# Three stationaries per chunk, with the high and low weight halves streamed as one operand

### What is the reference?

```python
dt = softplus(zxbcdt[..., D_INNER + CONV_DIM:] + dt_bias)          # step sizes: 12 columns of u @ in_proj_w.T
v = (x @ Wv).reshape(b, s, H, D).transpose(0, 2, 1, 3)             # values: 192 columns
...
return out @ Wo + bo                                               # output projection: 192 columns
scores = jnp.einsum('bsd,de->bse', x, gate_w) + gate_b             # gate scores: 4 columns
```

### What does the change do?

A new helper, `three`, streams the high and the low weights of a block together, as one moving operand of twice the width, into two neighbouring stretches of a bank; the third matmul adds to the first stretch. VectorE then adds the two stretches. For values this drain goes from ScalarE to VectorE, in two operations per chunk. For the output projection the bias matmul comes last, and the first addition of chunk c is issued ahead of the second of chunk c-1.

```diff
-        add(("v", c), c % 2, "act")
+        add(("v", c), c % 2, "dve")
...
-                        v.tensor_tensor(vv, bank(("dt",))[:, 0:CH * NH].rearrange("p (c h) -> p c h", c=CH),
-                                        dt_bias[:].unsqueeze(1).to_broadcast([P, CH, NH]), ALU.add).then_inc(S["drained_dve"], 1)
+                        ps = bank(("dt",))[:, 0:2 * CH * NH].rearrange("p (c k h) -> p c k h", c=CH, k=2)
+                        link(v.tensor_tensor(vv, ps[:, :, 0], dt_bias[:].unsqueeze(1).to_broadcast([P, CH, NH]), ALU.add))
+                        v.tensor_tensor(vv, ps[:, :, 1], vv, ALU.add).then_inc(S["drained_dve"], 1)
...
                 for j in range(HALVES):
                     stack(0, j)
+                for c in range(CH):
+                    dve.wait_ge(S["filled"], full(it, ("v", c)))
+                    ps = bank(("v", c))
+                    v.tensor_copy(v_tok[:, c, :], ps[:, 0:C_MODEL]).then_inc(S["v_part"], 1)
+                    dve.wait_ge(S["v_part"], at(it, "v_part", c + 1))
+                    v.tensor_tensor(v_tok[:, c, :], ps[:, C_MODEL:2 * C_MODEL], v_tok[:, c, :], ALU.add).then_inc(S["drained_dve"], 1)
                 maxima(0)
...
+                def finish_t2(c):
+
+                    dve.wait_ge(S["t2_part"], at(it, "t2_part", c + 1))
+                    v.tensor_tensor(t2[:, c, :], bank(("t2", c))[:, C_MODEL:2 * C_MODEL], t2[:, c, :], ALU.add).then_inc(S["drained_dve"], 1)
 
                 for c in range(CH):
                     dve.wait_ge(S["filled"], full(it, ("t2", c)))
-                    v.tensor_tensor(t2[:, c, :], bank(("t2", c))[:, 0:C_MODEL], x1[:, c, :], ALU.add).then_inc(S["drained_dve"], 1)
+                    ps = bank(("t2", c))
+                    v.tensor_tensor(t2[:, c, :], ps[:, 0:C_MODEL], x1[:, c, :], ALU.add).then_inc(S["t2_part"], 1)
+                    if c > 0:
+                        finish_t2(c - 1)
+                finish_t2(CH - 1)
...
-                for c in range(CH):
-                    out_of(("v", c), v_tok[:, c, :], bank(("v", c))[:, 0:C_MODEL])
...
+            def three(dst, weight, act_in, stop=True):
+
+                n = dst.shape[1] // 2
+                both = dst.rearrange("p (k n) -> p k n", k=2)
+                mm(both, act_in(A_HI), weight(slice(0, 2)), start=True, stop=False)
+                mm(dst[:, 0:n], act_in(C_LO), weight(0), start=False, stop=False)
+                return mm(both, act_in(B_MIX), weight(slice(2, 4)), start=False, stop=stop)
...
-                    five(bank(("v", c))[:, 0:C_MODEL], lambda w: w_qkv[:, w, 2 * C_MODEL:3 * C_MODEL],
-                         lambda a: qkv_in[:, a, tok(c)], False).then_inc(S["filled"], 1)
+                    three(bank(("v", c))[:, 0:2 * C_MODEL], lambda w: w_qkv[:, w, 2 * C_MODEL:3 * C_MODEL],
+                          lambda a: qkv_in[:, a, tok(c)]).then_inc(S["filled"], 1)
...
-                    mm(ps, bias_pick[:, 0:1].to_broadcast([64, P]), bias_rows[:], start=True, stop=False)
-                    five(ps, lambda w: w_o[:, w, :], lambda a: qkv_in[:, a, tok(c)], False, start=False).then_inc(S["filled"], 1)
+                    three(ps, lambda w: w_o[:, w, :], lambda a: qkv_in[:, a, tok(c)], stop=False)
+                    mm(ps[:, 0:C_MODEL], bias_pick[:, 0:1].to_broadcast([64, P]), bias_rows[:], start=False, stop=True).then_inc(S["filled"], 1)
```

More of the change, by code:

```diff
@@ L142 @@
 RANK = {n: i for who in ORDER for i, n in enumerate(ORDER[who])}
-DVE_STEPS = 110
+DVE_STEPS = 112
 UNITS = HALVES * EXPERTS * HT
@@ L276, in hybrid_block @@
                "gn_stats": 1, "gn_sq": 1, "gn_root": 1, "xn_ready": 1, "xhi_ready": 1, "xhat_ready": 1,
-               "dt_neg": 1, "dt_exp": 1, "dt_one": 1, "dt_log": 1, "da_ready": 1, "pad_zero": 1,
+               "v_part": CH, "t2_part": CH, "dt_neg": 1, "dt_exp": 1, "dt_one": 1, "dt_log": 1, "da_ready": 1, "pad_zero": 1,
                "conv_done": CONV_TILES, "silu_done": CONV_TILES, "ramp_ready": CH, "rep_ready": CH, "sbd_ready": 1 + (CH - 1) * HPG,
@@ L708, in front @@
                 col = ln_t[:, 0, :]
-                v.tensor_tensor(lgt, bank(("gate",))[:, 0:CH * EXPERTS].rearrange("p (c e) -> p c e", c=CH),
-                                gate_b[:].unsqueeze(1).to_broadcast([P, CH, EXPERTS]), ALU.add).then_inc(S["drained_dve"], 1)
+                ps = bank(("gate",))[:, 0:2 * CH * EXPERTS].rearrange("p (c k e) -> p c k e", c=CH, k=2)
+                link(v.tensor_tensor(lgt, ps[:, :, 0], gate_b[:].unsqueeze(1).to_broadcast([P, CH, EXPERTS]), ALU.add))
+                v.tensor_tensor(lgt, ps[:, :, 1], lgt, ALU.add).then_inc(S["drained_dve"], 1)
                 dve.wait_ge(reader(("gate",)), read(it, ("gate",)))
@@ L1071, in front @@
                         for c in range(CH):
-                            last = five(bank(("dt",))[:, c * NH:(c + 1) * NH], lambda w: w_in[:, w, W_DT:W_ALL],
-                                        lambda a: x_hat[:, a, tok(c)], False)
+                            last = three(bank(("dt",))[:, 2 * c * NH:2 * (c + 1) * NH], lambda w: w_in[:, w, W_DT:W_ALL],
+                                         lambda a: x_hat[:, a, tok(c)])
                         last.then_inc(S["filled"], 1)
@@ L1258, in front @@
                     pe.wait_ge(reader(("split2", c // CPH, 1)), read(it, ("split2", c // CPH, 1)))
-                    ps = bank(("t2", c))[:, 0:C_MODEL]
+                    ps = bank(("t2", c))[:, 0:2 * C_MODEL]
                     pe.wait_ge(reader(before(("t2", c))), freed(it, ("t2", c)))
-                    mm(ps, bias_pick[:, 0:1].to_broadcast([64, P]), bias_rows[:], start=True, stop=False)
-                    five(ps, lambda w: w_o[:, w, :], lambda a: qkv_in[:, a, tok(c)], False, start=False).then_inc(S["filled"], 1)
+                    three(ps, lambda w: w_o[:, w, :], lambda a: qkv_in[:, a, tok(c)], stop=False)
+                    mm(ps[:, 0:C_MODEL], bias_pick[:, 0:1].to_broadcast([64, P]), bias_rows[:], start=False, stop=True).then_inc(S["filled"], 1)
                 split("split3", "t2n_ready")
@@ L1267, in front @@
                 for c in range(CH):
-                    last = five(bank(("gate",))[:, c * EXPERTS:(c + 1) * EXPERTS], lambda w: w_gate[:, w, :],
-                                lambda a: ffn_in[:, a, tok(c)], False)
+                    last = three(bank(("gate",))[:, 2 * c * EXPERTS:2 * (c + 1) * EXPERTS], lambda w: w_gate[:, w, :],
+                                 lambda a: ffn_in[:, a, tok(c)])
                 last.then_inc(S["filled"], 1)
```

### What did one profiled run look like?

The page is one execution under the profiler, slowest core; times in us unless marked ns, Lnnn a source line. Parts: engine busy times, 40 slices in busy tenths (PEclk is TensorE's granted clock), DMA queues, the critical chain, the costliest instruction groups (busy, mean ns, idle before and its releaser), DMA issues.

```text
span 7634.2 us, 118241 instructions
## 1 busy us (share of the span) xinstructions
PE 6667.1 (87%) x39968; PEld 4840.5 (63%) x39968; DVE 3753.3 (49%) x8287; ACT 3280.4 (43%) x5414; POOL 1472.6 (19%) x1572
## 2 busy tenths in 40 slices
PE   4789889898898988989889898988989889898898
PEld 3456656666666665666666666666666666666567
DVE  6455363553636445364453645536455363544631
ACT  2334435344453444434444353443534435344453
POOL 1012122211222111121121221212221122211123
PEclk9779889798897988989888897988979889798898
DMA  1000000000000000000000000000000000000000
GB/s 48 5 6 7 9 5 3 9 7 9 5 6 6 7 9 5 11 5 3 9 5 11 5 3 9 7 9 5 3 9 7 9 5 3 9 7 9 5 5 5
DMA packets 21693, 58.74 MB, mean 8 GB/s; under 512 B 4538, under 2 KB 5380, under 8 KB 20996
## 3 DMA queue, kind: packets, MB, share of 16 engines
q1 hardware_dynamic: 20996, 50.05, 2.2%
HBM read 37.46 MB, written 12.58 MB: 7 GB/s over the span
## 4 chain that ended last, share of the span: by engine, by line
PE 61%; DVE 18%; issue 11%; POOL 6%; ACT 3%; DMA 0%; DVEq 0%; POOLq 0%; SPq 0%; ACTq 0%
DVE xs L566 9%; PE front_ps L985 8%; PE h_ps L985 6%; PE y_ps L1009 6%; PE front_ps L1203 6%; POOL h_lo L753 6%; PE front_ps L1033 5%; PE front_ps L1125 5%; PE h_ps L1174 3%; PE front_ps L1187 3%; PE front_ps L1216 3%; PE front_ps L1106 2%; PE front_ps L1143 2%; PE front_ps L1109 2%; PE y_ps L1006 2%
## 5 line engine op out<-in xcount | busy, mean ns | idle before, releaser
L753 POOL TENSOR_TENSOR h_lo<-h_raw,h_hi 128x512 fp32r<-128x512 f32 x768 | 1023.8, 1341 | 4430.6 <-ACT h_hi L838 4430.6
L1009 PE MATMUL y_ps<-w,h_hi 128*128 128x192 f32 x6144 | 1171.6, 289 | 106.7 <-POOL h_lo L753 106.3
L985 PE MATMUL h_ps<-ffn_in,w 128*128 128x512 f32 x3840 | 1133.9, 435 | 108.3 <-ACT h_hi L838 66.7
L1009 PEld LDWEIGHTS y_ps<-w,h_hi 128*128 128x128 f32 x6144 | 996.3, 197 | 227.1 <-POOL h_lo L753 137.0
L837 ACT ACTIVATE h_raw<-h_ps,b 128x512 f32<-128x512 f32 x768 | 528.3, 688 | 1062.2 <-PE y_ps L1009 863.6
L985 PEld LDWEIGHTS h_ps<-ffn_in,w 128*128 128x128 f32 x3840 | 755.5, 209 | 299.6 <-ACT h_hi L838 89.5
L1009 PE MATMUL y_ps<-w,h_lo 128*128 128x192 f32 x3072 | 860.2, 280 | 0.0
L661 DVE TENSOR_REDUCE mx<-h_ps 128x1 f32<-128x512 f32 (+3 forms) x1152 | 590.0, 552 | 397.3 <-PE h_ps L1174 286.3
L848 ACT ACTIVATE probs<-front_ps 128x512 f32<-128x512 f32 (+3 forms) x1152 | 505.1, 488 | 539.9 <-PE front_ps L1190 346.7
L566 DVE SCALAR_TENSOR_TENSOR xs<-x_pad,conv_w,xs 128x1024 f32<-128x1024 f32 x512 | 726.8, 1419 | 18.3
L455 DVE SCALAR_TENSOR_TENSOR t<-y_ps,gates,t 128x192 f32<-128x192 f32 x512 | 178.1, 410 | 1076.7 <-PE y_ps L1009 1076.7
(11 more groups left out here) (202 smaller groups left out, 10328.2 us busy)
## 6 DMA issues: line engine op xcount, KB each, us to landing
x_raw<-x_dram SPq DMA_DIRECT2D x16, 512.0 KB, 4.2
x_raw<-x_dram SPq DMA_DIRECT2D x32, 256.0 KB, 5.1
x_res<-x_dram SPq DMA_DIRECT2D x16, 512.0 KB, 4.0
out_dram<-h_raw SPq DMA_DIRECT2D x32, 256.0 KB, 2.0
x_res<-x_dram SPq DMA_DIRECT2D x16, 256.0 KB, 4.6
out_dram<-h_raw SPq DMA_DIRECT2D x32, 128.0 KB, 2.3
w_raw<-w_dram SPq DMA_DIRECT2D x4, 768.0 KB, 4.7
w_raw<-w_dram SPq DMA_DIRECT2D x4, 576.0 KB, 3.9
```

The lines of the kernel that those rows point to most:

```text
L753: p.tensor_tensor(h_lo[:, u % 2, :], h_raw[:, u % 2, :], h_hi[:, u % 2, :].bitcast(F32), ALU.subtract).then_inc(S["h_lo_ready"], 1)
L985: last = mm(dst, l, r, start=start and i == 0, stop=stop and i == 4)
L1009: last = mm(ps, hb[:, u % 2, tok(c)], w_2[:, ww, col, :], start=False, stop=ht == HT - 1 and i == 2, skip_group_check=True)
```

### How long did it take before?

| | |
|---|---|
| time, median of 3 runs | 7635.32 us (7622.31 to 7635.86) |
| profiled execution, its own time | 7636.13 us |
| its span | 7634.2 us |
| PE busy | 6667.1 us (87%) |
| DVE busy | 3753.3 us (49%) |
| ACT busy | 3280.4 us (43%) |
| granted TensorE clock, whole span | 0.874 of full speed |
| granted clock at 3456 to 3460, 3460 to 3467, 3467 to 3480 (first queries and keys, values, maxima) | 0.50, 0.80, 0.61 |
| granted clock at 3222 to 3241 (output projection) and 3250 to 3262 (gate scores) | 0.50, 0.50 |
| granted clock at 3300 to 3305 (step sizes) | 1.00 |
| step sizes: 40 matmuls of 128x12, from 3300.19 | 4.52 us |

### What was expected?

TensorE is busy 87% of the span, but the change acts mostly where engines take turns. Terms sum to +4.9 us an image, 78 us in all, leaned a little lower to 7705 us; range 7650 to 7745 us.

### Did it help?

New time over old: 1.0139, so slower.

| | before | after |
|---|---|---|
| time, median | 7631.26 us (7622.31 to 7635.86, 4 runs) | 7737.0 us (7726.41 to 7743.49, 4 runs) |
| ratio to before | | 1.0139, 95% interval 1.0121 to 1.0156 |
| profiled execution, its span | 7634.2 us | 7724.3 us |
| PE busy | 6667.1 us | 6560.6 us |
| DVE busy | 3753.3 us | 3894.2 us |

What follows compares the result with a forecast made beforehand.

Steps and rivals of the forecast that it cites:

- the sum: Per-image total over values, output projection, gate scores and step sizes: 6.6 + 1.3 - 3.2 + 0.2 = +4.9 us, 78 in all.
- Values: Drain on VectorE behind the stacks: 0.75 to 0.95 us a chunk with two banks, maxima start 6.6 us later.
- TensorE has nothing else there.: At the delayed row maxima behind the values: TensorE has no other work during the 6.6 us.
- Output projection: Second add queued behind the next chunk's first; fill and drain no longer overlap, about 2.1 us a chunk, 1.3 us lost.
- Gate scores: 40 matmuls in 8.6 us with VectorE idle behind them; 16 fewer save 3.4 us, less 0.2 for the second add.
- Step sizes: 16 short matmuls, 1.7 us of TensorE, while VectorE runs the convolution and reads the result long after; counted +0.2 us.
- Some of the delay may be taken up behind it.: Behind the values: part of the delay may be absorbed, so the forecast leans a little lower, to 7705 us.
- The strongest way to the other side: Expert matmuls absorb the values' delay, projection overlaps (-3.4); gates and projection leave about 7540 us; chance of faster 0.07.

### Why was the prediction right, and where its sizes were off?

The main cause of the slowdown is the drain of the values (the product that makes v from the normalised tokens). It moved from ScalarE, which did it beside VectorE's work on queries and keys, to VectorE, behind that work and ahead of the row maxima that the attention behind them waits for. The stretch from the first queries-and-keys operation to the first maximum grew from 6.76 to 14.01 us in each of 16 images and the maxima by 0.59: 7.84 us an image, 125 us in all. With the values alone put back the stretch was 6.76 us again, and the kernel took 7651.2 us in place of 7737.0. With the drain moved and the five matmuls kept, the stretch was 13.26 us: the move brings 6.5 of the 7.25 us, and the wider matmuls with their second operation the rest. The second cause is the output projection, 3.23 us an image. Against the two stand 3.41 us an image gained at the gate scores and 1.91 between the group norm's statistics and the first convolution.

The forecast was 7705 us, from 78 us in the sum and a little leaned off it; measured were 7737 us against 7631. The direction and the main cause were foreseen. That the time still lay under the upper bound of 7745 us is in part luck: a gain of some 29 us that no term of the sum held came to its aid, and without it the time would have been about 7766 us (an estimate from the stretch told below). Step by step:

- **Values: maxima 6.6 us later, with two banks in turn and refills at the lower clock.** Right in mechanism, 0.65 us too small. TensorE stood 4.70 us, then the drains took 7.7 us from the first copy to the first maximum. The mis-sized term is the pace with two banks: 0.75 to 0.95 us a chunk were forecast (eight of them are 6.0 to 7.6, not to 7.4), and 2.07 us for two chunks measured. VectorE's two operations were even cheaper than forecast, 0.66 us where they ran without a wait. But a refill, put at about 1.0 us, took 1.23 at a clock of 0.50 and begins only when the bank is free, so VectorE waited 0.66 us once and 0.46 twice. With four banks the waits fell away and 2.4 us an image with them.
- **"TensorE has nothing else there."** Right, and it has a consequence that the sum lacked: after standing, TensorE had a granted clock of 0.50 through the maxima, where it was 0.62 to 0.64 before in the 15 images of the loop. They took 9.17 us in place of 8.59, 9 us in all. Over all six kernels profiled here, the maxima took 9.17 us wherever their clock was 0.50, 8.57 to 8.59 at 0.62 to 0.65, 8.26 to 8.33 at 0.69 to 0.71 and 7.98 to 8.00 at 0.82 to 0.86, whatever else the kernel had changed.
- **Output projection: a chunk 2.1 us instead of 1.77, 1.3 us lost.** The mechanism, fill and drain no longer overlapping, is what was seen, with TensorE idle 0.71 us a chunk. The size was off. Six chunks at 0.33 us more would already have been 2.0 us, so the 1.3 does not follow from the forecast's own numbers. Measured, a chunk took 2.39 us at the lower clock and the stretch grew by 3.23 us an image (2.9 with the 0.35 that its start moved ahead), 46 us in place of 21. The mis-sized term is TensorE's own: estimated at 1.35 us, 1.71 measured. The estimate charged the matmuls with 0.32, 0.24 and 0.32 us; the rows have 0.48, 0.16 and 0.51. The matmul behind the bias matmul and the one ahead of it were both slower than forecast, also with four banks, where TensorE did not stand between chunks; among the values, which have no bias, the first distance was 0.32 where TensorE had not stood. And where fill and drain take turns the bias matmul counts with its full 0.56 us up to the addition, not with the 0.46 to the next matmul. With four banks in turn, the chunk took 1.61 us at the same clock, the stretch 11.9 us in place of 16.7 to 17.0, and 12.6 before the change: the bank wait alone undid what the projection could have given. That kernel took 7629.4 us, 108 us less, of which about 45 came with a higher clock in 10 of its images.
- **Gate scores: 16 matmuls fewer, 3.4 us saved, 0.2 for the second addition.** Measured 3.41 saved, and 0.15 lost from the first addition to the next image's statistics. The matmuls of 4 and of 8 columns both start 0.21 us apart, so the columns do not set the pace and the wider operand is free. That the load of the stationary operand sets it is an inference. The Trainium skill says, in "TensorE: Matmul & The Clock Gate", section "LDWEIGHTS (loading the stationary operand)", that the load takes the number of columns of the weights divided by 1.2, in ns: an estimate of 107 for 128 columns. The step sizes' 40 matmuls before the change agree at the full clock (4.52 us in all, their starts 110 ns apart); at a clock of 0.50 the gate's start 214 ns apart, twice the figure.
- **Step sizes: 1.7 us of TensorE off the path, +0.2.** The stretch changed by -0.05 us: off the path, as said.
- **Missing from the sum: ScalarE's idle time where one image turns into the next.** It fell from 6.2 to 4.1 us between the exponential of the gates and the first Gelu, 2.1 us an image in 15 images. TensorE's wait for that Gelu's output fell from 3.9 to 1.9 us, and the stretch up to the first convolution became 1.91 us shorter, 29 us in 15 images. In the images with the same clock over that stretch, 0.70 to 0.71, it took 28.8 to 29.4 us before and 26.4 to 26.9 after. With the values put back both were long again. Without this gain the forecast would have been further off.
- **"Some of the delay may be taken up behind it."** This step was wrong in its direction: nothing of note was taken up behind the values (from the first head's last shift to the low halves ahead of the projection 213.92 us against 214.24), and the lower clock added to the delay.

The strongest way to the other side named a delay absorbed by the expert matmuls and a projection that overlaps, at about 7540 us. The delay was not absorbed. The projection overlapped only when it had four banks, and the kernel then stood level with the one before, at 1.0003 (0.9987 to 1.002), with the values' loss still in it. That kernel with the values put back as well was not run.

### What carries over to other kernels?

Fewer matmuls gain nothing where they are paid for with drain work on the engine that the next stage waits for: look at which engine ends the wait behind a stage, and at its queue, before moving a drain onto it. When a drain becomes two operations, and the second is queued behind the next tile's first, two banks no longer let fill and drain overlap; another two banks were worth 0.78 us a chunk here, at the same clock. Streaming two operands as one was pure gain where the matmuls were so short that their columns did not set the pace, like the gate's, 0.21 us apart with 4 columns and with 8.

### What was not expected of the hardware?

**ScalarE's idle time at the end of the loop body depends on something that leaves with the eight copies.** The rows are ScalarE's table load ahead of the first Gelu of an image, and TensorE's first wait for that Gelu, in the timeline of the kernel after and then of the one with the values put back; the trace names nothing that ScalarE waited for ("issue").

```profile
3305.53 1.28 ACT L853 ACT_TABLE_LOAD   x1 [2.62 <-issue]
3308.14 2.07 PE L999 MATMUL h_ps<-ffn_in,w 128*128 128x512 f32 x4 [1.93 <-ACT h_hi L854]
```

```profile
3270.09 1.28 ACT L847 ACT_TABLE_LOAD   x1 [4.65 <-issue]
3272.71 2.50 PE L995 MATMUL h_ps<-ffn_in,w 128*128 128x512 f32 x5 [4.58 <-ACT h_hi L848]
```

From the exponential to the Gelu it took 4.1 us on average after the change, with four banks for the values, with four for the projection, and with the drain moved alone; 6.2 and 6.1 us before the change and with the values put back. The two long ones are the two in which ScalarE drains the values, eight instructions more in its loop. The records of ScalarE's sequencer in the same traces say where the time goes. The loop's branch stands 0.07 us behind the start of the exponential in all six kernels, and the first instruction behind it, a register operation, at about 2.6 us. The second one follows 0.1 us later in the four kernels with the short idle time, and 2.05 to 2.5 us later in the two with the long one, at all 14 turns of the loop. The semaphore that this second instruction asks for was raised 1.4 to 1.8 us behind the exponential's start at every turn, after the change and with the values put back alike, so ahead of both instructions. The trace shows neither work there nor a wait for another engine. That the code of the next pass had to arrive first would fit; it is not shown. Why eight instructions cost 2 us there stays open: no run changed ScalarE's number of instructions without the drain.

**The granted clock differed from image to image, and in stages that a run had not touched.** The projection ran at 0.50 in all 16 images before, though TensorE had no wait between chunks. With four banks and 1.61 us of the same work per chunk it rose in 10 of 16 images, and the chunk fell to 0.94 us. Which of the two it would be in an image no row of that stage told ahead. About 45 us of that kernel's 108 us gain hang on it (10 images at 4.2 to 4.6 us). With two banks after the change it was up for the first chunks in nine of the 16 images; with four banks for the values alone it was 0.50 in all 16.
